# Graph kernel, four layers: src rows normalised on ScalarE, run sums that scan PSUM, and other stage orders in three stages

## The chip, the cores and the metric
One core of one Trainium2 chip. The time is that of one execution on the device, in microseconds (us), median of several runs. Engines are TensorE (PE in the profile, its weight loads PEld), VectorE (DVE), ScalarE (ACT), GpSimd (POOL) and SyncE (SP). Here GpSimd does nothing but issue indirect transfers (gathers and scatters by row numbers), and SyncE nothing but issue plain transfers.

## The reference, cut to what matters
Four graph layers over 50,000 nodes of 128 features, each on `h = max(layernorm(x), 0)`, each added to x. The edges (25,000) are sorted by dst. Layer 0 is an attention in three rounds and isn't touched. The other three:

```python
# layer 1
Wh = h @ W;  logits = leaky_relu(a_src[src] + a_dst[dst])
alpha = exp(logits - seg_max[dst]) / denom[dst]
x = x + segment_sum(alpha * Wh[src], dst) + bias
# layer 2
mean = segment_sum(h[src], dst) / max(deg, 1)
x = x + (h + mean) @ W.T + b
# layer 3
neigh = segment_sum(h[src], dst) / max(deg, 1)
t = relu(h @ W_self + b_self + neigh @ W_neigh)
x = x + relu(t @ W_fc1 + b_fc1) @ W_fc2 + b_fc2
```

Nodes without an incoming edge take the same path with an empty sum.

## The kernel before
The program is a row of stages, each a block of its own that all engines leave together: setup, start tables, three attention rounds, then `layer_1`, `layer_2` and `layer_3`. The text calls the last three the first, the middle and the last stage.

Work comes in 50 edge chunks of 512 edges (four tiles of 128 rows) and, beside them in `layer_1` and `layer_2`, in 49 node units of 1024 nodes (halves 0 and 1). For an edge chunk GpSimd gathers the src rows from the table of nodes (and the dst rows in `layer_1`), one indirect transfer for each tile; in `layer_2` and `layer_3` the rows of the dst side lie in edge order (`edges_2`, `edges_3`) and SyncE loads them. Rows are normalised, turned into columns by TensorE, summed over runs of equal dst along the columns (a scan on VectorE that carries on from chunk to chunk), multiplied, and turned back; the new rows are stored in edge order for the next stage and scattered to the node table at the last edge of each run. For a node unit, rows are loaded, normalised, taken through the layer without an edge, and stored.

Each engine runs a list of steps, written out by hand, once for each slot: `run_slots`. A step `(lag, body)` works in slot s on chunk s - lag, a step with `UNITS` on unit s - lag. Within a slot an engine does its steps in the list's order, and each step begins with waits on semaphores that other engines' steps raise. Engines don't share a slot's time: only the waits tie them. SyncE's steps are transfers, in the list's order as well, and a step that waits keeps all that are behind it.

In `layer_2` before, VectorE normalises src rows into `xs` and dst rows into `xd` in one step, `norm` (L1395 to L1408). TensorE turns `xs` into the bank `ps_x`, ScalarE copies that through Relu to `sT` in SBUF (`s_to_sbuf`, L1470), and `run_sum` scans `sT` (L1417). Then TensorE turns `xd` into the same bank. `layer_3` does the same with a bank each; its `norm` is eight rows on VectorE. `layer_1` normalises on ScalarE already. Buffers: three of gathered rows, three of loaded edge rows in `layer_2` (`xe`), six in `layer_3`, two of new rows, six of node rows (`x3`).

The transfers of SyncE in `layer_2`: `load_edges` (`xe`, 256 KB, read by VectorE's `spread`, the edge statistics), `load_biased` (`xb`, 256 KB, read by `new_rows`), `load_nodes` (512 KB, read by `node_spread`), `store_edges` (256 KB, behind `new_rows`), `store_nodes` (512 KB, behind `node_rows(1)`). In `layer_1`: `load_nodes` (512 KB, read by `add_bias`), `store_nodes` (twice 512 KB, behind `node_rows(1)`), `store_edges` (twice 256 KB, behind `biased_rows`).

Of the kernel before, what the change touches and what calls it, by code (L numbers as in the profile page):

```python
# [12 lines left out]
P = 128  # L13
# [117 lines left out]
def scale_and_shift(a, outs, rows, rstd, shift):  # L131
    for j, (o, r) in enumerate(zip(outs, rows)):
        last = a.activation(o, r, ACT.Identity, bias=shift[:, j:j + 1], scale=rstd[:, j:j + 1])
    return last
# [801 lines left out]
def layer_1(nc, w, x1_tab, x2_tab, edges_2, edges_2b, x3_tab, x3_own):  # L936


    with ExitStack() as ctx:
# [27 lines left out]
        def _(sp):  # L967
# [14 lines left out]
            def store_edges(c, m):  # L982
# [6 lines left out]
                (0, load_nodes, UNITS), (6, store_nodes, UNITS), (7, store_edges)],  # L989
# [6 lines left out]
        def _(pool):  # L996
# [14 lines left out]
            def scatter(c, m):  # L1011
# [11 lines left out]
                (7, scatter), (0, gather)], turns)  # L1023
# [4 lines left out]
        def _(v):  # L1028
# [93 lines left out]
            def node_rows(h):  # L1122
# [18 lines left out]
        def _(a):  # L1141
# [57 lines left out]
            def node_to_sbuf(h):  # L1199
# [8 lines left out]
                (3, logits), (2, norm), (0, node_rstd, UNITS), (2, node_to_sbuf(1), UNITS), (5, inverse_z),  # L1208
                (4, exps), (2, s_to_sbuf), (1, node_to_sbuf(0), UNITS), (1, rstd), (2, d_to_sbuf),
                (0, node_norm, UNITS)], turns)  # L1210

        @block.tensor
        def _(pe):
# [47 lines left out]
            def node_layer_2(h):  # L1261
# [12 lines left out]
                (3, project_v), (1, node_layer_2(0), UNITS), (1, s_to_cols), (0, node_to_cols(0), UNITS),  # L1274
                (0, node_to_cols(1), UNITS), (1, d_to_cols), (4, r_to_rows), (1, project),
                (1, node_layer_2(1), UNITS)], turns)


def layer_2(nc, w, x2_tab, edges_2, edges_2b, x3_tab, edges_3, x3_own, out):
# [3 lines left out]
    with ExitStack() as ctx:  # L1283
        t = {"phase": "layer2"}
        alloc(nc, ctx, t, "gs0 gs1 gs2 xe0 xe1 xe2 xb0 xb1 xb2 xs xd sT dT same sum0 sum1 new0 new1 "
# [4 lines left out]
        alloc(nc, ctx, t, "lv nlv rs0 rs1 nrs0 nrs1 nsh0 nsh1 rd", [P, 2 * TILES])  # L1290
        alloc(nc, ctx, t, "ps_x ps_m ps_t ps_1 ps_2 ps_o ps_r", [P, CHUNK], F32, "psum")
        semaphores(nc, ctx, t,
                   "gathered0 gathered1 edges_in0 edges_in1 stats rstd x_ready turned cols_ready "
# [5 lines left out]
        total, new, mom, rs, nmom, nrs, nsh, xn, xo = (many(n) for n in "sum new mom rs nmom nrs nsh xn xo".split())  # L1299
# [9 lines left out]
        def _(sp):  # L1309
            def load_edges(c, m):  # L1310
                k = m % 2
                if c >= 2:
                    sp.wait_ge(edges_in[k], (c - k) * (DMA // 2))
                if c >= 3:
                    sp.wait_ge(t["x_ready"], c - 2)
                sp.dma_start(xe[m % 3][:, :], nodes(edges_2, c)).then_inc(edges_in[k], DMA)
# [22 lines left out]
            def store_nodes(c, m):  # L1339
# [5 lines left out]
                (5, store_edges), (1, load_edges), (0, load_nodes, UNITS), (6, store_nodes, UNITS),  # L1345
                (4, load_biased)], turns)
# [5 lines left out]
        def _(pool):  # L1352
            def gather(c, m):
# [3 lines left out]
                if c >= 3:  # L1357
                    pool.wait_ge(t["x_ready"], c - 2)
# [5 lines left out]
            def scatter(c, m):  # L1364
# [11 lines left out]
                (0, gather), (3, scatter)], turns)  # L1376
# [4 lines left out]
        def _(v):  # L1381
# [13 lines left out]
            def norm(c, m):  # L1395
                k = m % 2
                v.wait_ge(t["rstd"], c + 1)
                v.tensor_tensor(t["rd"][:, 0:TILES], rs[k][:, TILES:2 * TILES], w["deg"][:, bass.ds(c * TILES, TILES)],
# [3 lines left out]
                normalise(v, [tile(xs, j) for j in tiles], [tile(gs[m % 3], j) for j in tiles], mom[k], rs[k])  # L1402
# [5 lines left out]
                last.then_inc(t["x_ready"], 1)  # L1408
# [37 lines left out]
            def node_rows(h):  # L1446
# [10 lines left out]
                (4, node_rows(1), UNITS), (1, spread), (None, v.drain), (1, moments), (2, same_run),  # L1457
                (None, v.drain), (2, run_sum), (1, node_shifts, UNITS), (1, norm), (3, node_rows(0), UNITS),
                (0, node_spread, UNITS), (None, v.drain), (2, new_rows), (0, node_moments, UNITS)], turns)

        @block.scalar
        def _(a):
# [3 lines left out]
            def rstd(c, m):  # L1466
                a.wait_ge(t["stats"], c + 1)
                inverse_std(a, mom[m % 2], t["lv"], rs[m % 2], 2 * TILES, eps).then_inc(t["rstd"], 1)

            def s_to_sbuf(c, m):  # L1470
                a.wait_ge(t["turned"], 2 * c + 1)
                if later(c, 1):
                    a.wait_ge(t["sum_ready"], c)
                a.activation(t["sT"][:, :], t["ps_x"][:, :], ACT.Relu).then_inc(t["cols_ready"], 1)

            def d_to_sbuf(c, m):
# [3 lines left out]
                a.activation(t["dT"][:, :], t["ps_x"][:, :], ACT.Relu).then_inc(t["cols_ready"], 1)  # L1480
# [40 lines left out]
            def third(h):  # L1521
# [9 lines left out]
                (1, node_to_sbuf(0), UNITS), (1, d_to_sbuf), (0, node_rstd, UNITS), (1, first_relu(0), UNITS),  # L1531
                (1, node_to_sbuf(1), UNITS), (2, third(1), UNITS), (1, second_relu(0), UNITS), (0, rstd),
                (1, first_relu(1), UNITS), (0, node_norm, UNITS), (1, second_relu(1), UNITS),
                (1, third(0), UNITS), (0, s_to_sbuf)], turns)

        @block.tensor
        def _(pe):
            def s_to_cols(c, m):
                pe.wait_ge(t["x_ready"], c + 1)
                if later(c, 1):  # L1540
                    pe.wait_ge(t["cols_ready"], 2 * c)
                for j in tiles:
                    last = pe.transpose(tile(t["ps_x"], j), tile(xs, j), w["ident"][:, :])
                last.then_inc(t["turned"], 1)

            def d_to_cols(c, m):
                pe.wait_ge(t["cols_ready"], 2 * c + 1)
                for j in tiles:
                    last = pe.transpose(tile(t["ps_x"], j), tile(xd, j), w["ident"][:, :])
                last.then_inc(t["turned"], 1)  # L1550

            def project(c, m):
                pe.wait_ge(t["cols_ready"], 2 * c + 2)
# [46 lines left out]
            def node_to_rows(h):  # L1600
# [10 lines left out]
                (1, project), (1, node_fc1(1), UNITS), (1, node_fc2(0), UNITS), (2, node_to_rows(1), UNITS),  # L1611
                (0, s_to_cols), (0, node_to_cols(0), UNITS), (1, node_fc2(1), UNITS), (0, d_to_cols),
                (0, node_self(0), UNITS), (1, node_to_rows(0), UNITS), (0, node_to_cols(1), UNITS),
                (0, node_fc1(0), UNITS), (0, node_self(1), UNITS)], turns)


def layer_3(nc, w, x3_tab, edges_3, out):

    with ExitStack() as ctx:
        t = {"phase": "layer3"}  # L1620
        alloc(nc, ctx, t, "gs0 gs1 gs2 xe0 xe1 xe2 xe3 xe4 xe5 xs xd sT dT0 dT1 same sum0 sum1 avg "
# [3 lines left out]
        alloc(nc, ctx, t, "lv rs0 rs1", [P, 2 * TILES])  # L1625
        alloc(nc, ctx, t, "ps_s ps_d ps_m ps_1 ps_2 ps_o", [P, CHUNK], F32, "psum")
        semaphores(nc, ctx, t,
                   "gathered0 gathered1 edges_in0 edges_in1 stats rstd x_ready s_turned d_turned cols_ready "
# [4 lines left out]
        total, new, mom, rs, dT = (many(n) for n in "sum new mom rs dT".split())  # L1633
        gathered, scattered, edges_in = (many(n) for n in "gathered scattered edges_in".split())
        xs, xd = t["xs"], t["xd"]
        first, turns = 5, 6
# [17 lines left out]
        def _(pool):  # L1654
# [11 lines left out]
            def scatter(c, m):  # L1666
# [11 lines left out]
                (0, gather), (5, scatter)], turns)  # L1678
# [4 lines left out]
        def _(v):  # L1683
# [13 lines left out]
            def norm(c, m):  # L1697
                k = m % 2
                v.wait_ge(t["rstd"], c + 1)
                if later(c, 1):  # L1700
                    v.wait_ge(t["d_turned"], c)
                normalise(v, [tile(x, j) for x in (xs, xd) for j in tiles],
# [185 lines left out]
```

## Time and profile before

| | us |
|---|---|
| three runs: lowest, median, highest | 5268.41, 5269.19, 5274.34 |
| the profiled execution's own time | 5261.08 |
| its span | 5259.3 |
| first stage (`layer_1`), by its first and last rows | about 3225 to 4130 |
| middle stage (`layer_2`) | about 4130 to 4705 |
| last stage (`layer_3`) | about 4705 to 5259 |

Over the span PE is busy 3965.0 us (75%), DVE 4534.7 (86%), ACT 3678.7 (70%), POOL 3948.7 (75%). These are means over stages with different limits, so the stages are read one by one. A row of the timeline gives start, duration, engine, line, operation, what is written and read, and in brackets how long the engine was idle before it and what ended that. The gaps of 0.3 us in front of GpSimd's transfers, put down to "issue", do not count as busy. A duration of several instructions under one row (x4, x8) runs from the first start to the last end.

### The profile page before, as it was taken

To read this page: it belongs to the slowest core of one execution; us is meant where nothing else is said; L and a number is where in the kernel's file an instruction comes from. 1 tells how busy PE (TensorE), PEld (TensorE's weight loads), DVE (VectorE), ACT (ScalarE), POOL (GpSimd) and SP (SyncE) were. 2 spreads that over 40 slices of the span, in tenths; PEclk is the share of its full clock that TensorE was granted. 3 is DMA by queue.
4 is the path that set the end of the run, shared out by engine and by line. 5 is a ranking of instruction groups with operands and counts; after the bars stand their busy time and mean duration, and the time that the engine had idled before them with its cause. 6 is when DMAs were issued, how large, how long until landed. Compare 5 with 4: busy or idle time off the path is not lost. (4 is left out here: it accounts for less than half of the span.)

```text
span 5259.3 us, 63832 instructions
## 1 busy us (share of the span) xinstructions
PE 3965.0 (75%) x13484; PEld 2086.9 (40%) x13484; DVE 4534.7 (86%) x14999; ACT 3678.7 (70%) x7316; POOL 3948.7 (75%) x3508
## 2 busy tenths in 40 slices
PE   1111289999969999987999996776767599978887
PEld 1111144444424444433444443444444355545554
DVE  6999899999969999978999996988888799977665
ACT  2333288999969999987999997766666588853222
POOL 5989767777757777756777775777777677767777
PEclk6555599999989999998999998877777799988888
DMA  7999711111111111111222222444444566642222
GB/s 238 345 341 346 240 33 41 45 45 46 43 31 38 43 44 45 46 33 45 56 59 62 62 63 75 157 155 164 157 167 144 168 204 207 211 154 62 65 67 55
DMA packets 257699, 605.08 MB, mean 115 GB/s; under 512 B 73950, under 2 KB 79550, under 8 KB 257316
## 3 DMA queue, kind: packets, MB, share of 16 engines
q1 hardware_dynamic: 148516, 402.73, 21.7%
q0 software_dynamic: 108800, 198.28, 14.6%
q8 instruction: 114, 1.87, 0.1%
q14 instruction: 269, 2.20, 0.1%
HBM read 288.90 MB, written 336.59 MB: 119 GB/s over the span
## 5 line engine op out<-in xcount | busy, mean ns | idle before, releaser
L594 POOL DMA_INDIRECT rounds_hd<-h_table,all_dst_idx x600 | 654.4, 1091 | 182.8 <-issue 181.9
L594 POOL DMA_INDIRECT rounds_hs<-h_table,all_src_idx x600 | 618.3, 1031 | 193.9 <-issue 181.9
L908 PE MATMUL rounds_ps_hid<-rounds_n,all_w 128*128 128x512 f32 x1200 | 615.2, 616 | 16.3 <-ACT rounds_hid L820 12.5
L604 POOL DMA_INDIRECT h_table<-rounds_new,all_end_idx x400 | 426.2, 1065 | 218.0 <-issue 119.4
L918 PE MATMUL rounds_ps_y<-rounds_hid,all_w 128*128 128x512 f32 x1200 | 568.7, 597 | 0.1
L519 PE MATMUL start_ps_cnt<-all_ones_row,start_count 1*128 1x1 f32 x400 | 93.0, 350 | 480.6 <-DVE start_count L477 480.6
L407 POOL DMA_INDIRECT start_gx<-in_x,all_dst_idx x200 | 360.3, 1801 | 98.4 <-issue 53.4
L820 ACT ACTIVATE rounds_hid<-rounds_ps_hid,all_b 128x512 f32<-128x512 f32 x600 | 395.4, 686 | 27.9 <-PE rounds_ps_hid L908 13.0
L918 PEld LDWEIGHTS rounds_ps_y<-rounds_hid,all_w 128*128 128x128 f32 x1200 | 219.5, 190 | 304.8 <-issue 284.9
L604 POOL DMA_INDIRECT x_table<-rounds_new,all_end_idx x200 | 213.5, 1068 | 108.8 <-issue 60.3
L1370 POOL DMA_INDIRECT x_table<-layer_new,all_end_idx x200 | 222.0, 1110 | 90.5 <-issue 63.1
L908 PEld LDWEIGHTS rounds_ps_hid<-rounds_n,all_w 128*128 128x128 f32 x1200 | 207.5, 193 | 204.4 <-ACT rounds_hid L820 88.2
L1007 POOL DMA_INDIRECT gat_gs<-x_table,all_src_idx x200 | 235.6, 1178 | 69.4 <-issue 58.8
L1007 POOL DMA_INDIRECT gat_gd<-x_table,all_dst_idx x200 | 239.0, 1195 | 61.0 <-issue 60.7
L519 PEld LDWEIGHTS start_ps_cnt<-all_ones_row,start_count 1*128 1x128 f32 x400 | 88.8, 322 | 485.0 <-DVE start_count L477 485.0
L1017 POOL DMA_INDIRECT x_table<-gat_new,all_end_idx x200 | 218.0, 1090 | 70.8 <-issue 60.2
L1672 POOL DMA_INDIRECT out<-layer_new,all_end_idx x200 | 222.1, 1110 | 61.8 <-issue 58.2
L100 DVE BATCH_NORM_STATS2 rounds_st<-rounds_hs 128x6 f32<-128x128 f32 x600 | 130.8, 280 | 151.3 <-DMA rounds_hd<-h_table,all_dst_idx 151.0
L1662 POOL DMA_INDIRECT layer_gs<-x_table,all_src_idx x200 | 201.0, 1005 | 70.8 <-issue 52.7
L1360 POOL DMA_INDIRECT layer_gs<-x_table,all_src_idx x200 | 192.2, 961 | 67.1 <-issue 53.0
L506 ACT ACTIVATE start_h<-start_x,start_sh,start_rs 128x128 f32<-128x128 f32 x392 | 156.0, 480 | 114.3 <-DVE start_sh L128 114.3
L869 PE MATMUL rounds_ps_v<-rounds_sq_s,all_mean_op 128*128 128x512 f32 x300 | 179.1, 681 | 49.2 <-DVE rounds_ve L699 47.5
(292 smaller groups left out, 12957.2 us busy)
## 6 DMA issues: line engine op xcount, KB each, us to landing
layer_xe<-edges SPq DMA_DIRECT2D x100, 256.0 KB, 4.8
start_x<-in_x SPq DMA_DIRECT2D x49, 512.0 KB, 5.4
h_table<-start_h SPq DMA_DIRECT2D x49, 512.0 KB, 6.4
h_table<-start_a SPq DMA_DIRECT2D x49, 512.0 KB, 5.1
h_table<-start_b SPq DMA_DIRECT2D x49, 512.0 KB, 6.1
x_table<-start_q SPq DMA_DIRECT2D x49, 512.0 KB, 3.5
x_table<-start_p SPq DMA_DIRECT2D x49, 512.0 KB, 4.5
gat_x<-x_table SPq DMA_DIRECT2D x49, 512.0 KB, 5.0
```

What stands on the lines that cost most here:

```text
L407: pool.indirect_dma_start(out=tile(gx[m % 3], j), out_offset=None, in_=inp["x"][:, :], in_offset=AX(ap=tile(w["dst_idx"], c * TILES + j, 1 ...
L594: pool.indirect_dma_start(out=tile(rows, j), out_offset=None, in_=tabs[rnd][:, :], in_offset=AX(ap=tile(idx, c * TILES + j, 1), axis=0)).t ...
L604: pool.indirect_dma_start(out=tabs[rnd + 1][:, :], out_offset=AX(ap=tile(w["end_idx"], c * TILES + j, 1), axis=0), in_=tile(new[k], j), in ...
L820: a.activation(tile(hid[m % 2], j, CHUNK), ps_hid[j % 2][:, :], ACT.Gelu, bias=w["b1"][:, j:j + 1]).then_inc(t["gelu_done"], 1)
L908: pe.matmul(ps_hid[j % 2][:, :], tile(w["w1"], j), n3[m % 2][:, :], start=True, stop=True)\
L918: last = pe.matmul(t["ps_y"][:, :], tile(w["w2"], j), tile(hid[m % 2], j, CHUNK), start=j == 0, stop=j == HC - 1)
L1007: pool.indirect_dma_start(out=tile(rows, j), out_offset=None, in_=x1_tab[:, :], in_offset=AX(ap=tile(idx, c * TILES + j, 1), axis=0)).then ...
L1017: pool.indirect_dma_start(out=x2_tab[:, :], out_offset=AX(ap=tile(w["end_idx"], c * TILES + j, 1), axis=0), in_=tile(new[k], j), in_offset ...
L1360: pool.indirect_dma_start(out=tile(gs[m % 3], j), out_offset=None, in_=x2_tab[:, :], in_offset=AX(ap=tile(w["src_idx"], c * TILES + j, 1), ...
L1370: pool.indirect_dma_start(out=x3_tab[:, :], out_offset=AX(ap=tile(w["end_idx"], c * TILES + j, 1), axis=0), in_=tile(new[k], j), in_offset ...
L1662: pool.indirect_dma_start(out=tile(gs[m % 3], j), out_offset=None, in_=x3_tab[:, :], in_offset=AX(ap=tile(w["src_idx"], c * TILES + j, 1), ...
L1672: pool.indirect_dma_start(out=out[:, :], out_offset=AX(ap=tile(w["end_idx"], c * TILES + j, 1), axis=0), in_=tile(new[k], j), in_offset=No ...
```

## The change
In `layer_2` and `layer_3` ScalarE normalises the src rows and clips them at zero (`relu_scale_and_shift`: Relu with rstd as scale and -mean * rstd as bias, in a step `norm_s`; in `layer_3` the dst rows too). VectorE makes that bias (`shift_of`, 128x8). The turned src columns are no longer copied to SBUF: `run_sum` scans the PSUM bank, which has to stay until the scan is done. In `layer_2` src and dst have a bank each now. The loads of a gather buffer wait for `xs_ready`, those of `xe` for `xd_ready`, where both waited for `x_ready`. The lists of steps are reordered in all three stages, on all engines but SyncE in `layer_3`. `first` is 6 instead of 5 in `layer_3`, since the greatest lag is 6.

```diff
+def relu_scale_and_shift(a, outs, rows, rstd, shift):
+    for j, (o, r) in enumerate(zip(outs, rows)):
+        last = a.activation(o, r, ACT.Relu, bias=shift[:, j:j + 1], scale=rstd[:, j:j + 1])
     return last
...
@@ layer_1, SyncE @@
-                (0, load_nodes, UNITS), (6, store_nodes, UNITS), (7, store_edges)],
+                (0, load_nodes, UNITS), (7, store_edges), (5, store_nodes, UNITS)],
@@ layer_1, GpSimd @@
-                (7, scatter), (0, gather)], turns)
+                (0, gather), (6, scatter)], turns)
@@ layer_1, VectorE @@
-                (None, v.drain), (6, arguments), (3, moments), (5, max_before), (7, softmax_out),
-                (2, node_shifts, UNITS), (5, node_rows(1), UNITS), (6, sum_e), (7, new_rows),
-                (1, node_spread, UNITS), (None, v.drain), (5, above_max), (3, shifts), (6, sum_ve),
-                (1, node_moments, UNITS), (4, node_rows(0), UNITS), (7, biased_rows), (0, add_bias, UNITS),
-                (4, leaky), (2, spread)],
+                (5, node_rows(0), UNITS), (6, sum_ve), (3, node_shifts, UNITS), (2, node_moments, UNITS),
+                (5, above_max), (5, node_rows(1), UNITS), (0, add_bias, UNITS), (4, leaky), (2, spread),
+                (None, v.drain), (5, arguments), (6, softmax_out), (2, moments), (1, node_spread, UNITS),
+                (4, max_before), (7, biased_rows), (5, sum_e), (6, new_rows), (None, v.drain), (2, shifts)],
...
@@ layer_2, SyncE @@
-                (5, store_edges), (1, load_edges), (0, load_nodes, UNITS), (6, store_nodes, UNITS),
-                (4, load_biased)], turns)
+                (5, store_edges), (2, load_edges), (5, store_nodes, UNITS), (1, load_biased),
+                (0, load_nodes, UNITS)], turns)
@@ layer_2, GpSimd @@
-                (0, gather), (3, scatter)], turns)
+                (6, scatter), (0, gather)], turns)
@@ layer_2, VectorE @@
-                normalise(v, [tile(xs, j) for j in tiles], [tile(gs[m % 3], j) for j in tiles], mom[k], rs[k])
...
-                v.wait_ge(t["cols_ready"], 2 * c + 1)
-                v.tensor_tensor_scan(total[k][:, :], t["same"][:, :], t["sT"][:, :],
+                v.wait_ge(t["turned"], 2 * c + 1)
+                v.tensor_tensor_scan(total[k][:, :], t["same"][:, :], t["ps_s"][:, :],
...
-                (4, node_rows(1), UNITS), (1, spread), (None, v.drain), (1, moments), (2, same_run),
-                (None, v.drain), (2, run_sum), (1, node_shifts, UNITS), (1, norm), (3, node_rows(0), UNITS),
-                (0, node_spread, UNITS), (None, v.drain), (2, new_rows), (0, node_moments, UNITS)], turns)
+                (4, node_rows(1), UNITS), (0, node_spread, UNITS), (None, v.drain), (2, run_sum),
+                (0, node_moments, UNITS), (None, v.drain), (1, norm_d), (0, node_shifts, UNITS), (0, spread),
+                (None, v.drain), (3, node_rows(0), UNITS), (2, new_rows), (0, moments), (1, same_run)], turns)
@@ layer_2, ScalarE (s_to_sbuf goes, norm_s comes) @@
-                (1, node_to_sbuf(0), UNITS), (1, d_to_sbuf), (0, node_rstd, UNITS), (1, first_relu(0), UNITS),
...
+                (2, d_to_sbuf), (3, third(1), UNITS), (0, node_rstd, UNITS), (2, second_relu(1), UNITS),
+                (1, norm_s), (1, node_to_sbuf(1), UNITS), (1, first_relu(0), UNITS), (0, node_norm, UNITS),
...
@@ layer_3, GpSimd @@
-                (0, gather), (5, scatter)], turns)
+                (0, gather), (6, scatter)], turns)
@@ layer_3, VectorE and ScalarE @@
-                (0, spread), (None, v.drain), (0, moments), (1, run_sum), (None, v.drain), (3, new_rows),
-                (0, same_run), (0, norm), (1, averages)], turns)
+                (0, spread), (None, v.drain), (1, same_run), (0, moments), (None, v.drain), (0, shifts),
+                (2, averages), (4, new_rows), (1, run_sum)], turns)
...
-                (2, first_relu), (0, rstd), (2, second_relu), (1, d_to_sbuf), (0, s_to_sbuf)], turns)
+                (0, rstd), (0, norm), (1, d_to_sbuf), (3, second_relu), (2, first_relu)], turns)
```

## Rows read from the trace of the kernel before

**Rows 1.** By stage: stretch, length; PE, PEld, DVE, ACT, POOL busy; clock, DMA, GB/s.
```profile
3225.00:4130.00 905.00, 611.12 (x2272) 365.56 (x2272) 761.27 (x2539) 589.04 (x1390) 696.50 (x605) 0.77 0.47 154
4130.00:4705.00 575.00, 499.42 (x2572) 317.89 (x2572) 522.63 (x2483) 482.75 (x1082) 413.87 (x400) 0.97 0.64 197
4705.00:5259.00 554.00, 437.40 (x1900) 287.80 (x1900) 378.96 (x1550) 143.91 (x300) 422.39 (x400) 0.82 0.23 64
```

**Rows 2.** GpSimd's waits in the last stage: total us, times, longest.
```profile
POOL out L1672 <- issue: 58.2, 190, 0.7
```

**Rows 3.** The scans of the middle stage: count, shortest/median/longest ns, first and last start.
```profile
L1417 DVE TENSOR_TENSOR_SCAN layer_sum<-layer_same,layer_sum,layer_sT x50: 1283/1284/1286, 4148.7 to 4684.5; 128x512 f32<-128x512 f32 x50
```

**Rows 4.** Timeline of the middle stage, parts of one slot: start, us, engine.
```profile
4409.44 1.13 DVE L1428 SCALAR_TENSOR_TENSOR layer_new<-layer_ps_m,all_rdeg,layer_xb 128x128 f32<-128x128 f32 x4 [0.24 <-DMA layer_xb<-edges_2b]
4409.45 0.94 POOL L1360 DMA_INDIRECT layer_gs<-x_table,all_src_idx  x1 [0.30 <-issue]
...
4411.61 0.86 DVE L100 BATCH_NORM_STATS2 layer_st<-layer_gs 128x6 f32<-128x128 f32 x4
...
4413.32 0.64 DVE L105 BATCH_NORM_AGGREGATE layer_mom<-layer_st 128x2 f32<-128x6 f32 x8
...
4415.68 1.11 DVE L145 TENSOR_SCALAR layer_xs<-layer_gs,layer_mom,layer_rs 128x128 f32<-128x128 f32 x4
...
4421.97 0.66 DVE L1452 TENSOR_TENSOR layer_xo<-layer_ps_r,layer_x 128x512 f32<-128x512 f32 x1
```

**Rows 5.** GpSimd's transfers of the last stage: shortest/median/longest ns.
```profile
L1672 POOL DMA_INDIRECT out<-layer_new,all_end_idx x200: 981/1002/1960, 4736.1 to 5249.5; - x100
...
L1662 POOL DMA_INDIRECT layer_gs<-x_table,all_src_idx x200: 940/966/1756, 4704.3 to 5217.0; - x100
```

**Rows 6.** Timeline of the last stage: a scan and the scatter that starts in it.
```profile
4980.00 1.25 DVE L1713 TENSOR_TENSOR_SCAN layer_sum<-layer_same,layer_sum,layer_sT 128x512 f32<-128x512 f32 x1
...
4980.32 1.72 POOL L1672 DMA_INDIRECT out<-layer_new,all_end_idx  x1 [0.30 <-issue]
```

**Rows 7.** Timeline of ScalarE in the middle stage: one unit's eight normalised rows.
```profile
4415.73 3.19 ACT L133 ACTIVATE layer_xn<-layer_x,layer_nsh,layer_nrs 128x128 f32<-128x128 f32 x8
```

**Rows 8.** Timeline of SyncE's issues in the middle stage: three of one burst's five.
```profile
4399.51 0.32 SPq L1337 DMA_DIRECT2D edges<-layer_new  x1
...
4400.69 0.32 SPq L1332 DMA_DIRECT2D layer_x<-x_own  x1
4401.06 0.42 SPq L1342 DMA_DIRECT2D out<-layer_xo  x1
```

**Rows 9.** Transfers of the middle stage, 4200 to 4600: KB each, median us from issue to landing.
```profile
layer_x<-x_own SPq DMA_DIRECT2D x37, 512.0 KB, 5.7
out<-layer_xo SPq DMA_DIRECT2D x37, 512.0 KB, 7.0
...
layer_xe<-edges SPq DMA_DIRECT2D x37, 256.0 KB, 4.9
```

**Rows 10.** Timeline of VectorE in the first stage, parts of one slot.
```profile
3616.31 0.68 DVE L1103 TENSOR_TENSOR gat_newb<-gat_new,all_l_b 128x512 f32<-128x512 f32 x1
...
3618.18 0.69 DVE L1052 SCALAR_TENSOR_TENSOR gat_att<-gat_raw 128x512 f32<-128x512 f32 x1
3621.78 0.87 DVE L100 BATCH_NORM_STATS2 gat_st<-gat_gs 128x6 f32<-128x128 f32 x4 [2.92 <-DMA gat_gd<-x_table,all_dst_idx]
...
3626.49 0.18 DVE L128 SCALAR_TENSOR_TENSOR gat_nsh<-gat_nmom,gat_nrs 128x8 f32<-128x8 f32 x1
...
3629.62 1.63 DVE L100 BATCH_NORM_STATS2 gat_nst<-gat_x 128x6 f32<-128x128 f32 x8
```

**Rows 11.** Timeline of SyncE in the first stage: first and third issue of a burst.
```profile
3635.36 0.32 SPq L985 DMA_DIRECT2D edges<-gat_new  x1
...
3636.25 0.40 SPq L974 DMA_DIRECT2D gat_x<-x_table  x1
```

**Rows 12.** The node load of the first stage, 3400 to 3900: KB, median us to landing.
```profile
gat_x<-x_table SPq DMA_DIRECT2D x29, 512.0 KB, 5.1
```

More of the change, by code:

```diff
@@ L1284, in layer_2 @@
         t = {"phase": "layer2"}
-        alloc(nc, ctx, t, "gs0 gs1 gs2 xe0 xe1 xe2 xb0 xb1 xb2 xs xd sT dT same sum0 sum1 new0 new1 "
+        alloc(nc, ctx, t, "gs0 gs1 gs2 xe0 xe1 xe2 xb0 xb1 xb2 xs xd dT same sum0 sum1 new0 new1 "
                           "hA hB h1A h1B h2A h2B oA oB", [P, CHUNK])
@@ L1298, in layer_2 @@
         gs, xe, xb, x3 = many("gs", 3), many("xe", 3), many("xb", 3), many("x3", 6)
-        total, new, mom, rs, nmom, nrs, nsh, xn, xo = (many(n) for n in "sum new mom rs nmom nrs nsh xn xo".split())
+        total, new, mom, rs, sh, nmom, nrs, nsh, xn, xo = (
+            many(n) for n in "sum new mom rs sh nmom nrs nsh xn xo".split())
         gathered, scattered, edges_in, xb_in, edges_out, nodes_in, nodes_out = (
@@ L1357, in gather @@
                 if c >= 3:
-                    pool.wait_ge(t["x_ready"], c - 2)
+                    pool.wait_ge(t["xs_ready"], c - 2)
                 for j in tiles:
@@ L1407, in norm @@
                                            ALU.subtract, ALU.mult)
-                last.then_inc(t["x_ready"], 1)
+                last.then_inc(t["xd_ready"], 1)
             def same_run(c, m):
@@ L1466, in rstd, with norm_s @@
             def rstd(c, m):
-                a.wait_ge(t["stats"], c + 1)
+                a.wait_ge(t["stats"], 2 * c + 1)
                 inverse_std(a, mom[m % 2], t["lv"], rs[m % 2], 2 * TILES, eps).then_inc(t["rstd"], 1)
-            def s_to_sbuf(c, m):
-                a.wait_ge(t["turned"], 2 * c + 1)
+            def norm_s(c, m):
+                k = m % 2
+                a.wait_ge(t["stats"], 2 * c + 2)
                 if later(c, 1):
-                    a.wait_ge(t["sum_ready"], c)
-                a.activation(t["sT"][:, :], t["ps_x"][:, :], ACT.Relu).then_inc(t["cols_ready"], 1)
+                    a.wait_ge(t["turned"], 2 * c - 1)
+                relu_scale_and_shift(a, [tile(xs, j) for j in tiles], [tile(gs[m % 3], j) for j in tiles], rs[k], sh[k])\
+                    .then_inc(t["xs_ready"], 1)
             def d_to_sbuf(c, m):
@@ L1538, in s_to_cols @@
             def s_to_cols(c, m):
[L1539 removed]
+                pe.wait_ge(t["xs_ready"], c + 1)
                 if later(c, 1):
[L1541 removed]
+                    pe.wait_ge(t["sum_ready"], c)
                 for j in tiles:
[L1543 removed]
+                    last = pe.transpose(tile(t["ps_s"], j), tile(xs, j), w["ident"][:, :])
                 last.then_inc(t["turned"], 1)
             def d_to_cols(c, m):
[L1547 removed]
+                pe.wait_ge(t["xd_ready"], c + 1)
+                if later(c, 1):
+                    pe.wait_ge(t["cols_ready"], c)
                 for j in tiles:
[L1549 removed]
+                    last = pe.transpose(tile(t["ps_d"], j), tile(xd, j), w["ident"][:, :])
                 last.then_inc(t["turned"], 1)
             def project(c, m):
[L1553 removed]
+                pe.wait_ge(t["cols_ready"], c + 1)
                 pe.wait_ge(t["sum_ready"], c + 1)
@@ L1620, in layer_3 @@
         t = {"phase": "layer3"}
-        alloc(nc, ctx, t, "gs0 gs1 gs2 xe0 xe1 xe2 xe3 xe4 xe5 xs xd sT dT0 dT1 same sum0 sum1 avg "
+        alloc(nc, ctx, t, "gs0 gs1 gs2 xe0 xe1 xe2 xe3 xe4 xe5 xs xd dT0 dT1 same sum0 sum1 avg "
                           "h1 h2 new0 new1", [P, CHUNK])
@@ L1632, in layer_3 @@
         gs, xe = many("gs", 3), many("xe", 6)
-        total, new, mom, rs, dT = (many(n) for n in "sum new mom rs dT".split())
+        total, new, mom, rs, sh, dT = (many(n) for n in "sum new mom rs sh dT".split())
         gathered, scattered, edges_in = (many(n) for n in "gathered scattered edges_in".split())
         xs, xd = t["xs"], t["xd"]
-        first, turns = 5, 6
+        first, turns = 6, 6
         tiles = range(TILES)
@@ L1695, in moments, with shifts @@
                 moments_of(v, t["st"], mom[m % 2], 2 * TILES).then_inc(t["stats"], 1)
-            def norm(c, m):
+            def shifts(c, m):
                 k = m % 2
                 v.wait_ge(t["rstd"], c + 1)
-                if later(c, 1):
-                    v.wait_ge(t["d_turned"], c)
-                normalise(v, [tile(x, j) for x in (xs, xd) for j in tiles],
-                          [tile(g, j) for g in (gs[m % 3], xe[m]) for j in tiles], mom[k], rs[k])\
-                    .then_inc(t["x_ready"], 1)
+                shift_of(v, sh[k], mom[k], rs[k], 2 * TILES).then_inc(t["stats"], 1)
             def same_run(c, m):
```

76 lines of the change are left out of this document (40 added, 36 removed).

## Prediction
> **What bounds the kernel now.** I read the busy times by stage first [rows 1]. The change touches only the last three stages (905, 575 and 554 us), so the rest of the time stands still. In the last of them VectorE, ScalarE and TensorE all have room, and GpSimd seems to have it too, with 422 of 554 us busy. It has none: in its wait view [rows 2] nearly every gap is one of 0.30 us that ends in "issue" (58.2 us in 190 of 200 scatters), one ahead of each of its 400 indirect transfers. 422 + 400 x 0.30 = 542 of 554 us. The first of the three stages is alike: 605 transfers, 696 + 182 = 878 of 905 us, or 12 x (1.15 + 0.30) = 17.4 us a chunk. The middle stage is not: GpSimd has 414 + 120 = 534 of 575 us, VectorE 523 and ScalarE 483, and a chunk comes every (4684.5 - 4148.7) / 49 = 10.93 us [rows 3]. There VectorE is the tightest: in a slot of its timeline [rows 4] one row begins as the one before ends.
>
> So three questions decide: what sets the length of a GpSimd transfer in the last stage, what replaces VectorE as the limit of the middle one, and whether the new orders let the SyncE loads arrive in time.
>
> **The run sum from PSUM.** GpSimd's transfers in the last stage have medians of 1002 and 966 ns, but maxima of 1960 and 1756 [rows 5]. The long ones meet the scan: one that starts 0.32 us into a scan takes 1.72 us [rows 6]. The mean is 422.4 / 400 = 1.056 us against a middle of 0.984, so all stretching comes to 400 x 0.072 = 29 us. That scan reads two SBUF operands; the new one reads one of them from a PSUM bank. No scan of before does that. Bounds: it stretches GpSimd as now (0 us won) or not at all (29 us won, all of it, since GpSimd sets this stage). I take 29, by the nearest row: new_rows of the middle stage reads one PSUM and one SBUF operand, and a gather that starts with it takes 0.94 us [rows 4]. In the middle stage the same edit wins nothing, because GpSimd isn't its limit.
>
> The Trainium skill's page SBUF — State Buffer, section Who interferes with whom, says that a VectorE instruction with at most one SBUF input, outside the two-port modes, does not contend with GpSimd, and it infers from a probe that two SBUF inputs do not hold up descriptor generation either. By the first half the 29 us are won; by the second there would be nothing to win, which the 1.72 us of [rows 6] contradicts.
>
> **Normalising on ScalarE.** In the middle stage VectorE loses four rows (1.11 us [rows 4]) and a drain, and gains a tiny product: 10.93 becomes about 9.9. ScalarE loses a copy out of PSUM and gains four activations, half of a row of eight that takes 3.19 us, so 1.6 [rows 7]. It was busy 483 / 50 = 9.7 us a chunk, so it now needs at most 11.3, less the copy that goes: I take 11.0. By this part alone the limit moves from VectorE to ScalarE and the stage keeps its pace, 0 to +8 us. That src and dst columns no longer share a bank frees TensorE, which limits nothing here. In the last stage ScalarE goes from 144 / 50 = 2.9 to at most 2.9 + 3.2 = 6.1 us of a chunk of over 10, and VectorE gets lighter; both lie under GpSimd, and cost nothing while its 10.3 us a chunk stand.
>
> **GpSimd's order.** In the first of the three stages the sequence stays word for word: a scatter of lag 7 ahead of the gather and one of lag 6 behind it are the same. In the middle stage the scatter falls from 3 to 6 chunks back, in the last from 5 to 6; new_rows(c) waits for scatter(c-2), which in the middle stage now stands behind gather(c+3). One gather and one scatter take 534 / 50 = 10.7 us, and from the norm_s(c) that releases them to new_rows(c+2) there are two slots; this is hidden as long as a slot is over 10.7.
>
> **The new order of SyncE and VectorE, middle stage.** This I take for the deciding part. SyncE works its queue in order. Now that is store_edges, load_edges, load_nodes, store_nodes, load_biased, and the load of a chunk's edge rows runs a slot and more ahead of the VectorE statistics that read them. In the new order load_edges(c) stands behind store_nodes(c-4), load_biased(c), load_nodes(c+1) and store_edges(c-3). store_nodes(c-4) waits for VectorE's node_rows(1)(c-4), which is the first step of VectorE's slot c. The reader, spread(c), is a step in the middle of that same slot, and node_rows(0), new_rows, moments and same_run are queued behind it. So each slot has a loop: node_rows(1), then five transfers in a burst with the wanted one last, then spread, node_rows(0), new_rows, moments, same_run, and node_rows(1) again. What stands ahead of spread in the slot (node statistics, run sum, norm_d) is what is left of 9.9 us, about 5, and runs beside the transfers.
>
> The burst is the one of before in another order: 256 + 256 + 512 + 512 + 256 KB. Before, the 512 KB store is issued 1.55 us after the first transfer [rows 8] and lands 7.0 after its issue [rows 9], 8.55 in all, with 256 KB behind it. In one slot new_rows starts at 4409.44, on the landing of that last one [rows 4], 9.9 us after the first issue at 4399.51 [rows 8]. So the last of five lands after 8.6 to 9.9 us; I take 9.0. The rest of the loop, from the starts of the rows [rows 4]: spread 4413.32 - 4411.61 = 1.7, node_rows(0) and node_rows(1) 0.6 each, new_rows 1.1, moments and same_run 4415.68 - 4413.32 less a scan of 1.28 [rows 3], 1.1; with handovers 5.0. A slot is then 14.0 us, against 10.93. 46 of the 50 chunks are gated (c from 4); the first four run at about 9.9. 46 x 14.0 + 4 x 9.9 = 684, against 50 x 10.93 = 547; off that I take 6 us, since the last slots have no full burst. Sum: **+131 us**. Bounds by the landings: 13.6 and 14.9 us a slot, +112 and +172.
>
> **The new order, first of the three stages.** SyncE's load_nodes(c) stood behind store_edges(c-8) alone and was read a slot later. Now it stands behind store_edges(c-8) and store_nodes(c-6), and add_bias(c) reads it some 7 us after biased_rows(c-8) has released the burst; leaky, spread and all up to the next biased_rows are queued behind that wait. Loop: biased_rows and add_bias 3618.18 - 3616.31 = 1.9, leaky 0.7, then spread, arguments, moments, max_before and softmax_out 3626.49 - 3621.78 = 4.7, node statistics 1.6 [rows 10]: 9.0 with handovers. The burst is two of 256 and three of 512 KB. As third the load was issued 0.9 us after the first [rows 11] and landed 5.1 after its issue [rows 12], so after 6.0; behind it now land two more of 512 KB, at the (1.55 + 7.0) - (1.2 + 5.7) = 1.65 us that separate two such landings in the middle stage [rows 8, 9]: 9.3. I take 9.0, and 9.0 + 9.0 = 18.0 against GpSimd's 17.4; with the scatter of either I take +0.6 us over 41 gated chunks, **+25 us** (from 0, where it lands in 8, to +70, where it takes 10). GpSimd's stretching may move either way by some 20 us here, since other instructions now meet its transfers.
>
> **Sum**, against the profiled execution's own 5261.1 us (span 5259.3 and 1.8 around it): + 131 + 25 - 29 = 5388. The median of the runs shown is 8.1 us above that execution, so 5396 is forecast for a median.
>
> **Rivals.**
> Faster: SyncE's loads arrive in time, because store_nodes's wait is over well before the slot that reads. The middle stage then stands at ScalarE's 11.0 (0 to +8 us), the first at 17.4, and the last gains its 29: 5240 to 5248. It decides if the last of the burst lands within the 5 us that VectorE has to do ahead of spread. For it: by busy time all engines have room. Against: 8.6 us is the least that the rows give. 7%.
>
> No change: the place in the burst doesn't matter, and the edge rows land 4.9 us after their own issue, as now [rows 9]. Issue some 2 us after the release: 2 + 4.9 + 5.0 = 11.9 a slot, +34; the first stage's loop is 2 + 5.1 + 9.0 = 16.1 and hidden; less 29: 5274. Against it: the store in fourth place lands 2.1 us later after its own issue than the edge load in second. 6%.
>
> The scan from PSUM still stretches GpSimd: nothing is won in the last stage, 5425. It is also what that page's second half would give, by another reason. 12%.
>
> **How the numbers follow.** The forecast as worked out has 75%, the third rival 12%, both slower; 13% go to the first two. The range leaves these out. Its low end lies midway between the lower bound of a slot, 13.6, and the 11.9 of the second rival (12.7, +71), with nothing lost in the first stage: 5311. Its high end takes the 14.9 us, the +25 and half of the 29 (5452), or 14.0 with the +70 of the first stage (5441): 5450. Two runs of this kernel can be told apart by some 0.2%, 10 us: slower 0.88, same 0.05, faster 0.07.
>
> **What would show it.** Right: in the middle stage VectorE's largest wait is its edge statistics on the edge load, about 4 us in each of 46 slots, with slots near 14 us, and SyncE waits for node_rows; in the first of the three the bias add waits for its node load by about 2 us; in the last, no GpSimd transfer over 1.2 us and a chunk every 10.3 us. Wrong: the edge load landing before the node statistics are done; or the first stage losing over 70 us through a wait that I have not named, such as ScalarE behind the softmax.

## Result and the profile after

The changed kernel took 5345.79 us (median of 4 runs, 5342.75 to 5354.8) against 5270.57 before: ratio 1.0145 [1.0127, 1.0162], slower by some 75 us where 127 were forecast.

A stage is taken here from its first gather to the first gather of the next one (the last: to the end of the span), since the unchanged part ahead of these three varies between executions: the first of them began at 3222.2 to 3248.9 us in the profiles of after and of the eleven experiments, at 3234.7 before. The profile of after has it 14.2 us late, which no edit explains; stage lengths are compared, and totals by ratio.

| stage, us | before | after | difference | forecast |
|---|---|---|---|---|
| first of the three | 894.0 | 868.7 | -25.3 | +25 |
| middle | 575.6 | 699.0 | +123.4 | +131 |
| last | 555.0 | 524.8 | -30.2 | -29 |

The three stages of after, columns as in [rows 1]:
```profile
3249.00:4117.60 868.60, 667.22 (x2272) 394.40 (x2272) 763.49 (x2531) 581.83 (x1390) 640.40 (x600) 0.71 0.48 160
4117.60:4816.60 699.00, 547.14 (x2572) 352.85 (x2572) 482.62 (x2333) 521.30 (x1233) 393.14 (x400) 0.88 0.51 162
4816.60:5341.40 524.80, 372.89 (x1900) 254.26 (x1900) 285.25 (x1200) 267.33 (x650) 391.18 (x400) 0.92 0.23 68
```
In the middle stage every engine is less busy than the stage is long by 150 us and more: it waits. In the first, GpSimd (the fifth engine of the row) has lost 52 us of busy time against the same stage of before:
```profile
3234.70:4128.70 894.00, 611.12 (x2272) 365.56 (x2272) 761.01 (x2531) 587.79 (x1390) 692.57 (x601) 0.77 0.47 156
```

VectorE's waits in the middle stage of after (us in total, times, longest), its scans there, and rows of one slot of its timeline, with SyncE's first and last issue of the burst:
```profile
DVE layer_st L100 <- DMA layer_xe<-edges: 130.7, 43, 4.1
DVE layer_sum L1423 <- PE layer_ps_s L1551: 25.6, 33, 2.0
```
```profile
L1423 DVE TENSOR_TENSOR_SCAN layer_sum<-layer_same,layer_sum,layer_ps_s x50: 1278/1280/1281, 4140.4 to 4796.9; 128x512 f32<-128x512 f32 x50
```
```profile
4488.76 0.67 DVE L1458 TENSOR_TENSOR layer_xo<-layer_ps_r,layer_x 128x512 f32<-128x512 f32 x1
4489.46 0.34 SPq L1348 DMA_DIRECT2D out<-layer_xo  x1
4491.75 0.41 SPq L1322 DMA_DIRECT2D layer_xe<-edges  x1
4494.74 0.17 DVE L128 SCALAR_TENSOR_TENSOR layer_nsh<-layer_nmom,layer_nrs 128x8 f32<-128x8 f32 x1 [0.28 <-ACT layer_nrs L122]
4497.64 0.87 DVE L100 BATCH_NORM_STATS2 layer_st<-layer_gs 128x6 f32<-128x128 f32 x4 [2.73 <-DMA layer_xe<-edges]
4499.43 0.69 DVE L1458 TENSOR_TENSOR layer_xo<-layer_ps_r,layer_x 128x512 f32<-128x512 f32 x1
4501.93 0.68 DVE L1458 TENSOR_TENSOR layer_xo<-layer_ps_r,layer_x 128x512 f32<-128x512 f32 x1
4502.64 0.34 SPq L1348 DMA_DIRECT2D out<-layer_xo  x1
```
This is the forecast loop: node_rows(1) ends at 4489.4, SyncE's store follows at once, the edge load is issued last of five, the statistics that wait for it start at 4497.64, and 5.0 us later SyncE stores again. From the release (the end of node_rows(1)) to that start this slot takes 8.2 us, and 13.2 in all; it is one of the short ones. Over the 46 gated slots of the trace the means are 8.7, 5.0 and 13.7 (13.4 over all 49 distances between scans). VectorE waits in each of the 46, 3.1 us on average; the view puts three of these waits down to a gather. Its other wait, for the columns that TensorE turns (mean granted clock 0.88 here, 0.97 in [rows 1]), lies beside the transfers, ahead of the load's landing.

VectorE's waits in the first stage, in after and, below, in before:
```profile
DVE gat_x L1115 <- DMA gat_x<-x_table: 66.7, 42, 3.0
DVE gat_st L100 <- DMA gat_gd<-x_table,all_dst_idx: 10.9, 4, 5.2
```
```profile
DVE gat_st L100 <- DMA gat_gd<-x_table,all_dst_idx: 103.9, 33, 6.6
```
The forecast wait for the node load is there, 42 times at 1.6 us. Before, VectorE had waited 103.9 us in this stage for gathered rows; that wait is nearly gone. GpSimd's groups there (busy us, mean ns of one | idle before) show why it comes earlier with its rows; the mean over all 600 was 1.15 us before and is 1.07 now, and of the 600, 219 took over 1.2 us before and 99 do now:
```profile
L1023 POOL DMA_INDIRECT x_table<-gat_new,all_end_idx x200 | 224.3, 1122 | 74.3 <-issue 60.4 <-DVE gat_new L1105 13.6 <-DMA x_table<-gat_new,all_end_idx 0.3
L1013 POOL DMA_INDIRECT gat_gd<-x_table,all_dst_idx x200 | 215.6, 1078 | 61.0 <-issue 61.0
L1013 POOL DMA_INDIRECT gat_gs<-x_table,all_src_idx x200 | 200.5, 1003 | 92.7 <-issue 60.0 <-DVE gat_new L1105 26.8 <-POOLq L539 5.3
```
The last stage of after, transfers and scan (shortest/median/longest ns), against [rows 3, 5]:
```profile
L1682 POOL DMA_INDIRECT out<-layer_new,all_end_idx x200: 977/984/1090, 4851.7 to 5331.6; - x100
```
```profile
L1672 POOL DMA_INDIRECT layer_gs<-x_table,all_src_idx x200: 940/947/1022, 4816.6 to 5292.3; - x100
```
```profile
L1719 DVE TENSOR_TENSOR_SCAN layer_sum<-layer_same,layer_sum,layer_ps_s x50: 1261/1270/1274, 4831.3 to 5311.0; 128x512 f32<-128x512 f32 x50
```
No transfer is longer than 1.09 us; the longest had been 1.96. Fifty of them start in a scan, and none of these takes over 1.02.

### The profile page after: what moved, and what is told of

It is laid out like the page before. It is cut to its first block and busy times, and to the rows that moved or that the text cites. A ratio compares the mean times of both kernels' runs of the same rounds, so it can differ in the third digit from the quotient of the medians.

```text
span 5341.4 us, 63834 instructions
## 1 busy us (share of the span) xinstructions
PE 4013.1 (75%) x13484; PEld 2124.8 (40%) x13484; DVE 4402.0 (82%) x14499; ACT 3832.5 (72%) x7816; POOL 3856.1 (72%) x3508
## 3 DMA queue, kind: packets, MB, share of 16 engines
q0 software_dynamic: 108800, 198.28, 13.2%
## 5 line engine op out<-in xcount | busy, mean ns | idle before, releaser
L600 POOL DMA_INDIRECT rounds_hs<-h_table,all_src_idx x600 | 630.6, 1051 | 193.9 <-issue 181.9
L826 ACT ACTIVATE rounds_hid<-rounds_ps_hid,all_b 128x512 f32<-128x512 f32 x600 | 395.0, 686 | 30.7 <-PE rounds_ps_hid L914 30.3
L100 DVE BATCH_NORM_STATS2 layer_st<-layer_gs 128x6 f32<-128x128 f32 x400 | 87.2, 280 | 306.1 <-DMA layer_gs<-x_table,all_src_idx 175.3
L1013 POOL DMA_INDIRECT gat_gs<-x_table,all_src_idx x200 | 200.5, 1003 | 92.7 <-issue 60.0
L1013 POOL DMA_INDIRECT gat_gd<-x_table,all_dst_idx x200 | 215.6, 1078 | 61.0 <-issue 61.0
L1376 POOL DMA_INDIRECT x_table<-layer_new,all_end_idx x200 | 200.4, 1002 | 71.2 <-issue 59.4
L1682 POOL DMA_INDIRECT out<-layer_new,all_end_idx x200 | 199.4, 997 | 64.2 <-issue 59.1
```

The costliest lines, as they stand in the source:

```text
L100: v.bn_stats(stats[:, 6 * j:6 * j + 6], r)
L600: pool.indirect_dma_start(out=tile(rows, j), out_offset=None, in_=tabs[rnd][:, :], in_offset=AX(ap=tile(idx, c * TILES + j, 1), axis=0)).t ...
L826: a.activation(tile(hid[m % 2], j, CHUNK), ps_hid[j % 2][:, :], ACT.Gelu, bias=w["b1"][:, j:j + 1]).then_inc(t["gelu_done"], 1)
L1013: pool.indirect_dma_start(out=tile(rows, j), out_offset=None, in_=x1_tab[:, :], in_offset=AX(ap=tile(idx, c * TILES + j, 1), axis=0)).then ...
L1376: pool.indirect_dma_start(out=x3_tab[:, :], out_offset=AX(ap=tile(w["end_idx"], c * TILES + j, 1), axis=0), in_=tile(new[k], j), in_offset ...
L1682: pool.indirect_dma_start(out=out[:, :], out_offset=AX(ap=tile(w["end_idx"], c * TILES + j, 1), axis=0), in_=tile(new[k], j), in_offset=No ...
```

## Experiments

Theory after the result: the middle stage pays for the edge load's place behind node_rows(1); the last gains because GpSimd is no longer stretched; the first gains because there too GpSimd's transfers meet fewer long VectorE instructions, and that outweighs its new wait. Rivals: ScalarE's added rows, GpSimd's new order, or the place in the burst for the middle stage; the new orders by themselves for the last; chance for the first. The table gives for each kernel its stages in the profile, us, its median, and its ratio to the kernel before run beside it; the texts of the runs follow.

| kernel | first | middle | last | median, us | ratio [95%] |
|---|---|---|---|---|---|
| e1 edge load a slot earlier | 875.1 | 610.3 | 525.2 | 5252.6 | 0.9961 [0.9946, 0.9975] |
| e2 edge load second in its burst | 869.5 | 624.3 | 524.4 | 5266.0 | 0.9984 [0.9975, 0.9994] |
| e3 before + first stage's orders | 869.4 | 576.4 | 552.9 | 5247.3 | 0.9957 [0.9940, 0.9973] |
| e4 before + last stage's change | 895.8 | 576.5 | 524.7 | 5249.9 | 0.9960 [0.9945, 0.9974] |
| e5 e1 + GpSimd's old order | 874.2 | 548.6 | 525.7 | 5175.4 | 0.9836 [0.9821, 0.9852] |
| e6 first stage, SyncE's old order | 850.8 | 701.6 | 524.8 | 5312.8 | 1.0100 [1.0085, 1.0116] |
| e7 last stage, scan from an SBUF copy | 869.6 | 699.5 | 558.1 | 5362.4 | 1.0195 [1.0180, 1.0211] |
| e8 e5 + e6 | 850.5 | 548.8 | 526.3 | 5161.5 | 0.9809 [0.9796, 0.9823] |
| e9 before, biased rows from PSUM | 869.9 | 577.0 | 552.6 | 5240.7 | 0.9957 [0.9940, 0.9974] |
| e10 e2 + GpSimd's old order | 870.6 | 549.0 | 524.3 | 5185.2 | 0.9851 [0.9834, 0.9867] |
| e11 GpSimd's old order alone | 870.7 | 686.0 | 526.1 | 5310.7 | 1.0086 [1.0069, 1.0103] |

**e1.**
```
-                (5, store_edges), (2, load_edges), (5, store_nodes, UNITS), (1, load_biased),
+                (5, store_edges), (1, load_edges), (5, store_nodes, UNITS), (1, load_biased),
```


> The changed kernel with one number altered: in the middle stage SyncE issues the load of a chunk's edge rows with a lag of 1 instead of 2, so a whole slot earlier, in the same place of the same burst. Theory (the wait for that load is what the middle stage pays): VectorE's 131 us of waiting for the edge load goes, a slot falls from 13.4 to what ScalarE needs, 10.4 to 11.2 us (522 us busy over 50 chunks is the floor), the stage from 699 to some 540 to 575 us, the total from 5346 to 5190 to 5225. Rival A (ScalarE with its four more rows has become the limit as well): ScalarE runs nearly without a gap and a slot stays at 12 or more, total 5275 or more. Rival B (another load, that of the biased rows or of the node rows, is next behind the same release): VectorE then waits for one of these in most slots and the total falls by less than 60 us.

The wait for the edge load is gone, and 89 of the 123 us with it, but a slot still took 11.9, more than ScalarE needs. What VectorE and GpSimd wait for most in that stage:
```profile
DVE layer_new L1434 <- DMA x_table<-layer_new,all_end_idx: 80.6, 45, 3.5
```
```profile
POOL layer_gs L1366 <- ACT layer_xs L139: 90.7, 45, 6.0
```
All three expectations missed: the next limit is none of those named. VectorE's new_rows waits for the scatter of two chunks back, that scatter stands behind a gather in GpSimd's queue, and the gather waits for ScalarE's rows.

**e2.**
```
-                (5, store_edges), (2, load_edges), (5, store_nodes, UNITS), (1, load_biased),
+                (5, store_edges), (5, store_nodes, UNITS), (1, load_edges), (1, load_biased),
```


> The changed kernel with the middle stage's edge load moved from last to second in SyncE's burst, right behind the node store that waits for VectorE, with the same release. It asks what the place in the burst is worth. Theory of the prediction's bounds (transfers of a burst share the way, and the last lands 8.2 us after the release, as measured): in second place the load lands 0.4 us of issue plus about 5 after the release, a slot is 5.4 + 5.0 = 10.4 and so at ScalarE's limit of 10.4 to 11.2, total 5190 to 5225, with little or no wait for the load. Rival (place doesn't matter, each lands some 6.3 us after its own issue): 0.4 + 6.3 + 5.0 = 11.7 a slot, 46 x (13.4 - 11.7) = 78 us less, total about 5268, with a wait for the load in most slots.

The total fits the rival, but for another reason: VectorE waits in 10 slots of 33 for the load (6.4 us in 400) and in 33 for the scatter of e1. The place is priced by e10.

**e3**, only the first stage's new orders, on the kernel before.


> The kernel before with only the new orders of the first of the three stages. Theory from the profile of the changed kernel: VectorE's new wait for the node load (1.6 us a chunk) takes the place of a wait for the gathered rows that was there anyway, and GpSimd's transfers meet fewer long VectorE instructions, so the stage is some 11 us shorter: 5259 against 5270. The prediction's term: 25 us longer, 5295. Rival: nothing of either sign, within 5 us of 5270, and the 11 us of the profile are chance or come from another part.

The stage is 24.6 us shorter, so the gain is no chance and needs none of the other edits; the 11 us of the expectation were the 25 less the late start of the profile of after.

**e4**, only the last stage's change, on the kernel before.


> The kernel before with only the last stage's change (ScalarE normalises, the run sum scans PSUM, new orders). Theory: GpSimd's transfers are no longer stretched by the scan, a chunk comes every 10.3 instead of 10.9 us, and the total is 29 to 30 us lower, 5241. Rival (the gain in the last stage hangs on what the stage before leaves behind): less than 15 us.

The stage is 30.3 us shorter and the median 25, where 29 to 30 were expected: as the theory has it.

**e5**, e1 and:
```
-                (6, scatter), (0, gather)], turns)
+                (0, gather), (3, scatter)], turns)
```


> The changed kernel with the middle stage's edge load a slot earlier (lag 1) and, besides, GpSimd's old order in that stage: the gather first, the scatter 3 chunks back instead of 6. With the earlier load alone the stage took 610 us, 11.9 a chunk, and VectorE's new rows waited for an earlier scatter, 60.5 us in 400. Theory: that scatter now stands in GpSimd's queue behind a gather that waits for ScalarE's normalised rows, so a second loop of two slots runs norm, gather, scatter, landing, new rows; the old order cuts it. Then the stage falls to ScalarE's own floor of 10.5 us a chunk, 540 to 565 us, and the total to 5180 to 5210. Rival: the wait only moves, to ScalarE or to SyncE's loads, and the stage stays at 600 or more, the total at 5240 or more.

The scatter wait is gone and the stage is 27 us shorter than before. From 4200 to 4600 us ScalarE waits 0.2 us in all: it is the limit now. So the theory holds, with the total 5 us below its range.

**e6**, first stage, SyncE:
```
-                (0, load_nodes, UNITS), (7, store_edges), (5, store_nodes, UNITS)],
+                (0, load_nodes, UNITS), (6, store_nodes, UNITS), (7, store_edges)],
```


> The changed kernel with SyncE's old order in the first of the three stages alone: the node load again stands behind the edge stores only, not behind the node stores too. Theory: the load's wait (66.7 us of VectorE's time in this stage) sets its 17.1 us a chunk now that GpSimd's transfers meet fewer long VectorE instructions; without the two transfers ahead of it the load lands some 1.5 us sooner, and the stage falls from 869 towards GpSimd's 640 + 180 us, to 830 to 850; total 5311 to 5330. Rival (the wait is in the slack of a stage that GpSimd sets): VectorE waits for the gathered rows instead, the stage keeps its 869 us, total 5340 to 5352.

```profile
DVE gat_st L100 <- DMA gat_gd<-x_table,all_dst_idx: 44.1, 36, 7.2
DVE gat_x L1115 <- DMA gat_x<-x_table: 15.2, 15, 3.2
```
The stage is 17.9 us shorter. Of the 51.5 us less for the node load, 33 come back as waits for gathered rows, so GpSimd is close behind. The wait was on the path, and the rival falls.

**e7**, last stage: ScalarE copies ps_s to sT, and
```
-                v.tensor_tensor_scan(total[k][:, :], t["same"][:, :], t["ps_s"][:, :],
+                v.tensor_tensor_scan(total[k][:, :], t["same"][:, :], t["sT"][:, :],
```


> The changed kernel with one step undone in the last stage: ScalarE copies the turned src rows out of PSUM (0.6 us a chunk more for it), and the run sum scans that copy. All orders stay new. Theory: the 30 us of the last stage come from the scan's second operand alone, so GpSimd's transfers are stretched to 1.5 to 1.9 us again where they start in the scan, and the stage goes from 525 back to some 550 us; total 5372 to 5378. Rival (the gain comes from the new order or from VectorE's lighter load): the stage stays within 8 us of 525 and the total at 5346.

One scan and the gather that starts in it:
```profile
5007.64 1.28 DVE L1719 TENSOR_TENSOR_SCAN layer_sum<-layer_same,layer_sum,layer_sT 128x512 f32<-128x512 f32 x1 [1.66 <-ACT layer_sT L1763]
5008.11 1.56 POOL L1672 DMA_INDIRECT layer_gs<-x_table,all_src_idx  x1 [0.30 <-issue]
```
In after a gather that starts 0.37 us behind a scan (5023.52) takes 0.94:
```profile
5023.52 1.27 DVE L1719 TENSOR_TENSOR_SCAN layer_sum<-layer_same,layer_sum,layer_ps_s 128x512 f32<-128x512 f32 x1
5023.89 0.94 POOL L1672 DMA_INDIRECT layer_gs<-x_table,all_src_idx  x1 [0.30 <-DVE layer_new L1736]
```
The stage is back at 558.1, with every new order in place. GpSimd's busy time goes from 391 to 416 us, 25 of the 33; the rest are its waits. The total rose by 0.5% in ratio, 26 us. The rival falls. The stage in e7, columns as in [rows 1]:
```profile
4792.00:5350.00 558.00, 389.15 (x1900) 262.20 (x1900) 290.45 (x1200) 291.24 (x700) 416.35 (x400) 0.89 0.23 64
```

**e8.**


> The changed kernel with the three order edits together: in the first of the three stages SyncE's old order, in the middle one the edge load a slot earlier and GpSimd's old order. Theory: the parts add, since they lie in different stages: 5346 less 25 for the first and less 135 to 165 for the middle, 5150 to 5185, below both kernels. Rival: the waits share a bound, and the sum falls short of the parts by 30 us or more.

The parts add: ratio 0.9809, the fastest kernel of this study.

**e9**, the kernel before, first stage; the biased rows leave out the dst rows:
```
-                v.tensor_tensor(newb[k][:, :], new[k][:, :], w["l2_b4"][:, :], ALU.add)
+                v.tensor_tensor(newb[k][:, :], t["ps_r"][:, :], w["l2_b4"][:, :], ALU.add)
```


> The kernel before, with one operand of one VectorE instruction in the first of the three stages changed: the biased rows add the bias to the PSUM bank that new_rows has just read, instead of to the SBUF rows that new_rows wrote, and TensorE waits for them before it fills that bank again. This leaves the dst rows out of the biased rows. Same instruction, length and place, but one SBUF operand instead of two. Theory (this stage is set by GpSimd, and 44 of its transfers take 1.46 us because they meet this instruction): these take 0.96, GpSimd's busy time falls by 44 x 0.5 = 22 us, and the stage from 894 to 870 to 878, the total by 16 to 24 us. Rival (the length of GpSimd's transfers doesn't set this stage, and the 25 us that the new orders won there have another source): the stage stays within 6 us of 894.

The instruction and the gather that starts with it, before and in e9:
```profile
3616.31 0.68 DVE L1103 TENSOR_TENSOR gat_newb<-gat_new,all_l_b 128x512 f32<-128x512 f32 x1
3616.35 1.46 POOL L1007 DMA_INDIRECT gat_gd<-x_table,all_dst_idx  x1 [0.30 <-issue]
```
```profile
3621.62 0.68 DVE L1103 TENSOR_TENSOR gat_newb<-gat_ps_r,all_l_b 128x512 f32<-128x512 f32 x1
3621.65 0.94 POOL L1007 DMA_INDIRECT gat_gd<-x_table,all_dst_idx  x1 [0.31 <-issue]
```
24.1 us in the stage from one operand, with all of the old orders; GpSimd is busy for 666 us of it, 692 before. So the length of GpSimd's transfers sets this stage of before, as the theory has it.

**e10**, e2 with the order of e5 on GpSimd.


> The changed kernel, middle stage, with the edge load second in SyncE's burst behind the same release (lag 1, right behind the node store) and GpSimd's old order, so that nothing else is in the way. It prices the place in the burst. Theory (a transfer early in the burst lands early): 0.4 + 4.7 + 5.0 = 10.1, under ScalarE's 10.65 a chunk, so the stage is 549 to 560 us, as with the load a whole slot earlier, with next to no wait for the load; total some 150 below the changed kernel, 5190 to 5200 where that takes 5346. Rival (each load takes 6.3 us from its own issue, wherever it stands): 11.7 a slot, 590 us, with a wait in most slots.

```profile
DVE layer_st L100 <- DMA layer_xe<-edges: 5.8, 9, 1.6
```
The stage takes 549.0, with VectorE's wait for the load at these 5.8 us, 9 times in 400: with the same release, second place is worth as much as a whole slot. The rival falls. The total is 5 us below the theory's range.

**e11**, the edit of e5 on GpSimd alone.


> The changed kernel with GpSimd's old order in the middle stage and nothing else. Theory: the loop through SyncE's burst sets the stage by itself at 13.4 a slot, and GpSimd's loop of 11.9 lies under it: the stage stays at 699, within 8 us, and the total at 5346. Rival (the two add up): the stage falls by the 62 us that the same edit won where the load was early, to some 640.

Neither. The stage is 13 us shorter in the profile: the load is read 8.5 us after the release for 8.7 in after (means of the gated slots; 8.8 in e6 and e7, whose middle stage is that of after), and the rest of the loop is 5.0 in all. The ratio puts the gain near 31. But the profiled execution, 5325.35, is the slowest of its four, and its first stage began 8 to 12 us later than in the profiles of e9 and e10; so the gain may be anything from 13 to 31. VectorE still waits for the edge load (133.0 us, 45 times), so the burst is the main limit, but GpSimd's order is no bystander of it. Why the load lands sooner stays open.

## Why the prediction was right and wrong

**Slower, by the middle stage: right.** The loop, its gate and its members came as described, in the 46 slots that were forecast. The rest of the loop measured the forecast 5.0, the landing 8.7 for 9.0, the slot 13.7 for 14.0. So +123 for +131. e1 and e10 show it: an earlier load takes the wait away, and an earlier place with the same release nearly so.

**ScalarE's 11.0 a chunk, 0 to +8: wrong in sign.** With nothing in its way (e5, e10) the stage is 549, 27 us under before. The copy out of PSUM that goes weighs 0.6, not the 0.3 that was allowed for it, and slots of 10.3 (the scans of e5, mean of 49) replace 10.93. In the changed kernel none of this was seen, since the burst covered it.

**GpSimd's order "hidden as long as a slot is over 10.7": wrong.** The loop was looked at as one gather and one scatter; norm_s, the scatter's landing, new_rows and VectorE's steps up to the next norm_d belong to it. e1 shows 11.9 a slot, and e5, by that order alone, 62 us less; in the changed kernel itself, with slots of 13.7, the order still costs 13 to 31 (e11).

**"The place in the burst doesn't matter": rightly set low.** Second place all but ends the wait (e10). e2 alone would have misled: there the scatter's loop gave the time that the rival had named.

**First stage, +25: wrong in sign, and nearly the whole miss (50 of the 59 us by which the stages fell short of their terms).** Two things were mis-sized. The node load was read 7.7 and 8.1 us after its burst began in the two slots below, 8.2 on average over the 41 gated ones, not 9.0:
```profile
3600.78 0.32 SPq L991 DMA_DIRECT2D edges<-gat_new  x1
3602.70 1.14 SPq L980 DMA_DIRECT2D gat_x<-x_table  x1
3617.25 0.32 SPq L991 DMA_DIRECT2D edges<-gat_new  x1
```
```profile
3608.43 1.29 DVE L1115 TENSOR_TENSOR gat_x<-gat_x,all_l_b 128x512 f32<-128x512 f32 x2 [0.99 <-DMA gat_x<-x_table]
3625.35 1.30 DVE L1115 TENSOR_TENSOR gat_x<-gat_x,all_l_b 128x512 f32<-128x512 f32 x2 [1.45 <-DMA gat_x<-x_table]
3633.74 0.66 DVE L1109 TENSOR_TENSOR gat_newb<-gat_new,all_l_b 128x512 f32<-128x512 f32 x1
```
With the next release at 3634.4, the end of the last row, the loop closes in 16.5 and 17.2 in these two slots, in 17.05 on average, not 18.0; the rest of it measured 8.85 for 9.0. And the 17.4 of GpSimd against which it was set was no constant: it holds 12 transfers whose length depends on which VectorE instruction each meets. The prediction put this aside as "either way by some 20 us"; it was the larger term. With 640 us busy over 600 transfers GpSimd needs 12 x (1.07 + 0.30) = 16.4 a chunk, so the load's loop sets the pace of after. e9 shows that these lengths set the stage of before, e6 that the loop takes back 18 us of the gain: without it the bursts come every 16.4. That one new order rather than another placed the transfers better was not tried apart.

**The last stage, -29: right**, in size and cause (e4, e7). The rival with 12% falls: the scan from PSUM doesn't stretch GpSimd's transfers. The Trainium skill's page SBUF — State Buffer, section Who interferes with whom, has it that a VectorE instruction with at most one SBUF input, outside the two-port modes, doesn't contend with GpSimd; e9's 0.94 us and after's 0.94 agree. Its inference that two SBUF inputs don't hold up descriptor generation is not borne out: e7's 1.56 and the 1.46 of before. These transfers also take their row numbers from SBUF, and no run here tells which part of a transfer is held up.

## What to carry to other kernels

In an in-order DMA queue, follow each load to what releases the transfer ahead of it, and ask how far its reader stands behind that: a load one lag earlier was worth 89 us here (e1), second place in the burst 75 (e2), and either of them 137 with GpSimd's old order (e5, e10 against e11). An engine's transfer length is not a constant of the engine; where it is the limit, list which VectorE instructions its long instances meet, and see whether these can read an operand from PSUM. And when one wait is removed, count the next loop through the same engines before calling it hidden.

## What the runs showed of the hardware

A GpSimd indirect transfer that starts with or in a VectorE instruction of two SBUF operands ended some 0.8 us after the end of that instruction: 0.79 in [rows 6], 0.82 in before's biased rows, 0.75 in e7's scan. In the last stage of before all 41 transfers over 1.2 us start in a scan, and they end 0.75 to 0.80 us after it. With one operand in PSUM a gather took its plain 0.94. Reading PSUM cost VectorE next to nothing: the scan took 1.28 us in the middle stage before [rows 3] and after, and 1.25 [rows 6] and 1.27 in the last.
